# A three-part fused decoder layer on one core: the first step's exponentials move ahead of three score copies, and the weight splitting is spread over later steps

## The chip, the cores and the metric

One core of a Trainium2 chip runs the whole program. The metric is the device time of one execution in microseconds (us); less is better. Engine names are those of the profile: PE is TensorE's matmul row and PEld its weight loads, ACT is ScalarE, DVE is VectorE, POOL is GpSimd, SP is SyncE.

## The reference

```python
x = x + attn(layernorm(x), wq, wk, wv, wo)          # B=4, S=256, H=256
x = x + softmax(scores(ctx, ctx; Wq, Wk) * mask) ...# cross scores weigh the normed x
x = x + expert_layer(layernorm(x))                  # 32 masked ternary experts, top 1

# attn: 16 query heads, 4 key/value heads, head size 128, rotary positions
gate = einsum('bnhd,bshd->bhsn', kmean, q)          # chunks of 32 keys, the best 4 are kept
scores = where(allowed & causal, q @ k.T * scale, -inf)
o = softmax(scores) @ v
return o @ wo
# cross scores: q and k are both projections of ctx, [B, 256, 64]
scores = (ctx @ Wq.T + bq) @ (ctx @ Wk.T + bk).T * 64 ** -0.5 * qc_score
```

The first two lines are abridged; `qc_score` is the normed x of the first sum.

## The kernel before, in words

The attention runs as 4 batches of 8 steps (`body(b, first, last)` on every engine, with `l` the step in the batch; batch 0 has `first` set). A step handles two of the 16 heads. Every engine runs its own list in the order in which the code is written; semaphores tie the lists together.

One step `l` on PE is: scores of step `l`, then the projections (K and Q) for step `l+2`, then the transposes of the probabilities of step `l-1`, the output product of step `l-2`, and `weigh`, the product of probabilities and values of step `l-1`. On ACT it is: `swaps` (half-swapped copies of the new K and Q), the copy `pT` of the transposed probabilities of `l-1`, the four exponentials of step `l`, `product_hi` (a rounded copy of the last product), and the four scalings of the probabilities by the reciprocal sums. On DVE it is: `softmax_max` (the gate, the choice of chunks, and the row minima that the exponentials wait for), `cosines`, `reciprocals`, `ot_lo`, and in the even steps `chunk_sums`. POOL does the rest of the rotation and multiplies one expert's mask by the ternary weights in each step.

Float32 products are made from a rounded high part and a low remainder. Ten weight slices, in the order K, Q0, V, Q1, O0, Q2, Q3, O1, O2, O3 (numbered 0 to 9), are loaded by SP. `split_hi(i)` on ACT writes slice i's high part `w_hi` after its load, and `split_lo(i)` on DVE writes its low part `w_lo` after that high part. PE waits on `w_lo_ready` before the first use of a slice: the projections of step 2 of batch 0 need Q2 (slice 5, so a count of 6), those of step 4 need Q3, and the output products of steps 2, 4, 6 and 8 need O0, O1, O2 and O3. The dictionaries `LATE_HI` and `LATE_LO` say which slice is split at the end of which step of batch 0: on ACT right after the scalings, on DVE right after `ot_lo` and `chunk_sums`. On DVE step 3 then has `norm_stats(1)` and step 4 `norm_apply(1)`, which write the next batch's normed rows; PE transposes those (into `xnT_hi` and `xnT_lo`) in step 5.

Before the steps, PE multiplies the cross scores of all batches into four PSUM banks (`spare`); two of them are the score banks of step 1, and the other two hold the running output `y` and the product `ot`. ACT copies each to `xscore` in the loop over `NT // 2`, and every copy adds 1 to `setup_by_act`, which stands at 4 before them. PE waits for a count of 8 before the scores of step 1.

Of the kernel before, what the change touches and what calls it, by code (L numbers as in the profile page):

```python
# [11 lines left out]
P = 128  # L12
KC = H // P
TT = S // P
NT = B * TT
# [18 lines left out]

SLICES = ["K", "Q0", "V", "Q1", "O0", "Q2", "Q3", "O1", "O2", "O3"]

LATE_HI = {0: 6, 1: 7, 2: 8, 3: 9}
LATE_LO = {0: 5, 1: 6, 2: 7, 3: 8, 4: 9}
XN_UNIT = 2048.0
LAST = B - 1  # L40
RING = 22
# [8 lines left out]
def program(nc, x, ctxT, smask, kmask, wq, wk, wv, wo, xw, ffw, ffscale, masks, tables, consts, causal, out, scratch):  # L50
# [13 lines left out]
    ALU, ACT, AX = mybir.AluOpType, mybir.ActivationFunctionType, mybir.AxisListType  # L64

    with ExitStack() as ctx:
# [30 lines left out]
        probs, pT = pp[:, 0:2], pp[:, 2:4]  # L97
# [39 lines left out]
        last_i = sb("last_i", [P, E_N + 1], i32)  # L137
# [26 lines left out]
        nm = [small[:, 4 * i:4 * i + 4] for i in range(2)]  # L164
        top = small[:, 408:424].rearrange("p (h n) -> p h n", h=2)
        sums = [small[:, 16 + 4 * i:20 + 4 * i] for i in range(2)]
# [22 lines left out]
        sc = banks[:, 2:6]  # L189
# [16 lines left out]
        scores_ready, row_min_ready, exp_ready, probs_ready = sem("scores_ready"), sem("row_min_ready"), sem("exp_ready"), sem("probs_ready")  # L206
        probsT_in_bank, probsT_ready = sem("probsT_in_bank"), sem("probsT_ready")
# [14 lines left out]
        setup_by_pe, setup_by_act, setup_by_dve = sem("setup_by_pe"), sem("setup_by_act"), sem("setup_by_dve")  # L222
# [9 lines left out]
        def use(b, l, name):  # L232

            return PRE + N_USE * b + USE0[l] + USES[l].index(name)
# [8 lines left out]
        def need(eng, s, n):  # L243

            if not isinstance(n, int) or n > 0:
                eng.wait_ge(s, n)
# [183 lines left out]
        def _(act):  # L430
# [4 lines left out]
            def split_hi(i):  # L435
                act.wait_ge(weight_loaded[i], 16)
                nc.scalar.activation(w_hi[:, i, :], raw[SLICES[i]], ACT.Copy).then_inc(w_hi_ready, 1)
# [22 lines left out]
            for i in range(4):  # L460
                act.wait_ge(setup_by_pe, i + 1)
                nc.scalar.activation(xqk[:, i % 2, (i // 2) * 512:(i // 2 + 1) * 512], spare[i][0:CTX, :], ACT.Identity,
                                     bias=xb_sb[:, i % 2:i % 2 + 1]).then_inc(setup_by_act, 1)
            for i in range(NT // 2):
                act.wait_ge(setup_by_pe, 5 + i)
                nc.scalar.activation(xscore[:, 2 * i:2 * i + 2, 0:S], spare[i].rearrange("p (t n) -> p t n", t=2), ACT.Copy,
                                     scale=CTX ** -0.5).then_inc(setup_by_act, 1)
                if i == 0:
                    split_hi(4)
            split_hi(5)  # L470

            def body(b, first, last):
                for l in range(STEPS):
                    v = b * STEPS + l
                    def swaps():
                        if not (last and l >= 6):
                            for name in USES[l]:
                                if name in ("K", "Q"):
                                    i = PRE + ROPE0[l] + (0 if name == "K" or l % 2 else 1)
                                    halves(i, rope(b, l, name), use(b, l, name), bank(l, name), 1 if name == "K" else 2)  # L480
                    if last and l == 2:
                        post_act(b - 1, 3)
                    if not first and not last and l == 7:
                        post_act(b - 1, 6)
                    swaps()
                    if last and l == AT_COLUMNS:
                        act.wait_ge(tl["expert_columns"], 1)
                        nc.scalar.activation(expT[:, 0:4 * P], proj[:, 0], ACT.Copy)
                        nc.scalar.activation(expT[:, 4 * P:NA * P], proj[:, 1, 0:(NA - 4) * P], ACT.Copy).then_inc(tl["expT"], 1)
                    if l == 5 and not last:  # L490
                        act.wait_ge(xnT_in_bank, b + 2)
                        nc.scalar.activation(xnT_hi[:, :, :].rearrange("p k s -> p (k s)"), proj[:, bank(6, "K"), :], ACT.Copy).then_inc(xnT_hi_ready, 1)
                    if not (first and l == 0):
                        act.wait_ge(probsT_in_bank, v)
                        need(act, product_in_bank, v - 1)
                        qq = (l - 1) % 2
                        nc.scalar.activation(pT[:, :, :], sc[:, 2 * qq:2 * qq + 2, 0:384], ACT.Copy).then_inc(probsT_ready, 1)  # L497
                    need(act, probsT_in_bank, v)
                    q = l % 2
                    for h in range(2):  # L500
                        act.wait_ge(row_min_ready, 2 * v + h + 1)
                        nc.scalar.activation(probs[:, h, 0:P], sc[:, 2 * q + h, 0:P], ACT.Exp, bias=nm[q][:, h:h + 1],  # L502
                                             scale=-1.0, accum_out=sums[q][:, h:h + 1])
                        last_i = nc.scalar.activation(probs[:, h, P:384], sc[:, 2 * q + h, P:384], ACT.Exp,  # L504
                                                      bias=nm[q][:, 2 + h:3 + h], scale=-1.0, accum_out=sums[q][:, 2 + h:3 + h])
                    last_i.then_inc(exp_ready, 1)
                    if last and l == AT_LOGITS:
                        post_act(b - 1, 6, proj[:, bank(4, "K"), :])

                    def product_hi():  # L510

                        act.wait_ge(product_in_bank, v)
                        need(act, output_added, v - 1)
                        copy_ot(oT_hi[:, :, :].rearrange("p k s -> p (k s)"), oT_hi_ready)

                    if not (first and l == 0):
                        product_hi()
                    act.wait_ge(recips_ready, v + 1)
                    for h in range(2):
                        nc.scalar.activation(probs[:, h, 0:P], probs[:, h, 0:P], ACT.Copy, scale=rsum[q][:, h:h + 1])  # L520
                        last_i = nc.scalar.activation(probs[:, h, P:384], probs[:, h, P:384], ACT.Copy, scale=rsum[q][:, 2 + h:3 + h])  # L521
                    last_i.then_inc(probs_ready, 1)
                    if first and l in LATE_HI:
                        split_hi(LATE_HI[l])
                    if l == 0:
                        for i, name in enumerate(("V0", "V1")):
                            act.wait_ge(proj_filled, use(b, 0, name) + 1)
                            nc.scalar.activation(values[:, i, :], proj[:, bank(0, name), :], ACT.Copy).then_inc(proj_read_by_act, 1)
                    if last and l == AT_LOGITS:
                        post_act(b - 1, 7)  # L530
                    if not first and not last and l != 6:
                        post_act(b - 1, l)
# [49 lines left out]
        def _(dve):  # L582
# [28 lines left out]
            def split_lo(i):  # L611
                dve.wait_ge(w_hi_ready, i + 1)
                nc.vector.tensor_tensor(w_lo[:, i, :], raw[SLICES[i]], w_hi[:, i, :].bitcast(fp32), ALU.subtract).then_inc(w_lo_ready, 1)  # L613
# [68 lines left out]
            times_cos(1, 1, 2, qt[:, 0])  # L682
            chunk_sums(0, 0)
            times_cos(2, 0, 2, qt[:, 1])
            for i in range(2, 5):
                split_lo(i)

            def ternary():
# [45 lines left out]
            def body(b, first, last):  # L734
                for l in range(STEPS):
                    v = b * STEPS + l
# [38 lines left out]
                    if first and l == 0:  # L775
                        ternary()
                    if first and l in LATE_LO:
                        split_lo(LATE_LO[l])
                    if l == 4 and not last:
                        norm_apply(b + 1)  # L780
                    if not first and not last:
# [272 lines left out]
        def _(pe):  # L1054
# [94 lines left out]
            def weigh(v, g):  # L1149

                pe.wait_ge(probsT_ready, v + 1)
                need(pe, oT_hi_ready, v)
                need(pe, oT_lo_ready, v)
                for h in range(2):
                    mm(ot[:, h * S:(h + 1) * S], values[:, 0, g * D:(g + 1) * D], pT[:, h, 0:S], start=True, stop=False)  # L1155
                    i = mm(ot[:, h * S + P:(h + 1) * S], values[:, 1, g * D:(g + 1) * D], pT[:, h, S:384], start=False, stop=True)  # L1156
                i.then_inc(product_in_bank, 1)
# [20 lines left out]
            def body(b, first, last):  # L1178
                for l in range(STEPS):
# [19 lines left out]
                    if first and l == 0:  # L1199
                        pe.wait_ge(setup_by_dve, 2)  # L1200
                    if first and l == 1:
                        pe.wait_ge(setup_by_act, 8)
                    scores(v, l)
                    if first and l == 0:
                        cross_products()
# [32 lines left out]
                    if not (first and l == 0):  # L1238
                        if not first and not last and l == 7:
                            pe.wait_ge(logits_read, b + 1)  # L1240
                        if last and l == AT_COUNTS:
                            pe.wait_ge(tl["ranked"], 1)
                        if l == 1:
                            pe.wait_ge(proj_read_by_act, use(b, 0, "V1") + 1)
                        weigh(v - 1, ((l - 1) % STEPS) // 2)
                    if last and l == AT_LOGITS:
                        pe.wait_ge(x2T_ready, b)
# [222 lines left out]
```

## Time and profile before

| What | Value |
|---|---|
| Median of 3 runs | 355.44 us (355.08 to 356.62) |
| The profiled execution's own time | 357.4 us |
| Its span, first to last instruction | 355.5 us |
| PE busy | 314.3 us, 88% of the span |
| ACT busy | 227.3 us, 64% |
| DVE busy | 238.5 us, 67% |
| Mean granted TensorE clock | 0.966 of full speed |

The span is the distance from the first to the last recorded instruction; the program's own time has 1.9 us around it. A share of busy time is a mean over stages that have different limits. In the rows of a timeline an instruction's record may begin before the one ahead of it has ended, by up to about 0.1 us.

### The profile page before, as it was taken

Reading aid. Unit: us, or ns where it says so; the run is one execution under the profiler, and the core shown is the slowest. Engines: PE = TensorE matmul, PEld = TensorE weight load, DVE = VectorE, ACT = ScalarE, POOL = GpSimd, SP = SyncE. Lnnn points to the kernel's source line nnn. Section 1 sums busy time; section 2 is a strip of 40 time slices with the busy share of each in tenths; the row PEclk is TensorE's granted clock in tenths of the full one; section 3 lists DMA queues with packets and bytes.
Section 4 is the critical chain, followed back from the end, with each engine's and each line's share of the span. In section 5 each row is a group of like instructions: output and inputs, shape, how many; then the busy total and the mean of one; then the engine's idle time right before and its main releaser. Section 6 shows DMA issues by size and latency. Waiting matters only on the chain.

```text
span 355.5 us, 7219 instructions
## 1 busy us (share of the span) xinstructions
PE 314.3 (88%) x2191; PEld 271.9 (76%) x2192; DVE 238.5 (67%) x872; ACT 227.3 (64%) x619; POOL 186.2 (52%) x192
## 2 busy tenths in 40 slices
PE   8897899899999999999999999957999487578994
PEld 3576798799898888988988898856997385446882
DVE  4667767855467688576777857689488867867052
ACT  3778999678688969786787889666477361210000
POOL 6456576875458756654775584545248901100060
PEclk9999999999999999999999999998899989878998
DMA  7993041515000000000000000000002300000021
GB/s 242 377 365 66 2 83 38 106 21 113 2 0 3 1 0 3 0 0 0 0 0 0 0 2 0 3 2 0 2 22 72 92 0 2 1 0 2 2 79 41
DMA packets 6062, 15.49 MB, mean 44 GB/s; under 512 B 721, under 2 KB 2961, under 8 KB 6033
## 3 DMA queue, kind: packets, MB, share of 16 engines
q0 software_dynamic: 2000, 6.74, 8.3%
q1 hardware_dynamic: 3728, 7.89, 6.3%
q10 hardware_dynamic: 304, 0.49, 0.6%
q8 instruction: 15, 0.25, 0.3%
q14 instruction: 15, 0.11, 0.1%
HBM read 17.46 MB, written 1.86 MB: 54 GB/s over the span
## 4 chain that ended last, share of the span: by engine, by line
PE 52%; DVE 19%; ACT 14%; issue 11%; DMA 2%; DVEq 1%; SPq 0%; ACTq 0%
PE banks L1155 8%; PE banks L1120 8%; PE banks L1137 5%; PE banks L1166 4%; PE banks L1382 4%; PE banks L1327 4%; ACT pp L497 4%; PE banks L1156 3%; PE banks L1126 3%; PE banks L1146 3%; ACT qs L447 3%; PE banks L1135 3%; DMA experts<-in_wq_dram 2%; ACT oT_hi L440 2%; PE banks L1113 2%
## 5 line engine op out<-in xcount | busy, mean ns | idle before, releaser
L323 POOL TENSOR_TENSOR qs<-qs,tab_sb 128x512 f32<-128x512 f32 (+1 forms) x48 | 53.8, 1120 | 50.4 <-ACT qs L447 50.3
L1155 PE MATMUL banks<-pp,values 128*128 128x256 f32 x128 | 42.2, 412 | 10.4 <-ACT pp L497 9.1
L326 POOL TENSOR_TENSOR qs<-qs 128x512 f32<-128x512 f32 x32 | 41.6, 1300 | 9.2 <-DVE qs L584 5.3
L446 ACT ACTIVATE qs<-banks 64x512 f32<-64x512 f32 (+1 forms) x48 | 25.1, 523 | 29.4 <-PE banks L1120 26.2
L1137 PE MATMUL banks<-kt,qs 128*128 128x264 f32 x128 | 43.0, 418 | 0.0
L382 POOL TENSOR_TENSOR experts<-experts,tern_h 128x512 f16<-128x512 f16 (+1 forms) x32 | 39.7, 1244 | 1.8 <-DVE tern_h L697 1.8
L1166 PE MATMUL banks<-w_hi,oT_hi 128*128 128x256 f32 x128 | 39.0, 305 | 0.0
L1166 PE MATMUL banks<-w_lo,oT_hi 128*128 128x256 f32 x128 | 36.2, 283 | 0.0
L1166 PE MATMUL banks<-w_hi,oT_lo 128*128 128x256 f32 x128 | 36.2, 283 | 0.0
L584 DVE TENSOR_TENSOR oT_lo<-banks,oT_hi 128x512 fp32r<-128x512 f32 x32 | 22.0, 688 | 18.3 <-ACT oT_hi L440 18.2
L1146 PE MATMUL banks<-con_all,pp 128*128 128x128 f32 x192 | 27.2, 279 | 6.3 <-ACT pp L521 6.3
L521 ACT ACTIVATE pp<-pp,small 128x256 f32<-128x256 f32 x64 | 32.0, 499 | 0.0
L1155 PEld LDWEIGHTS banks<-pp,values 128*128 128x128 f32 x128 | 20.0, 197 | 14.9 <-ACT pp L497 11.7
L504 ACT ACTIVATE pp<-banks,small 128x256 f32<-128x256 f32 x64 | 30.6, 478 | 0.0
L722 DVE CUSTOM_DVE_ANT_1 banks<-banks,small 128x256 f32<-128x256 f32 x64 | 26.1, 448 | 5.8 <-DVE small L718 5.8
L520 ACT ACTIVATE pp<-pp,small 128x128 f32<-128x128 f32 x64 | 25.2, 394 | 7.4 <-DVE small L727 7.4
L1120 PE MATMUL banks<-xnT_hi,w_hi 128*128 128x256 f32 x128 | 27.1, 293 | 1.8 <-DVE w_lo L613 1.0
L1156 PEld LDWEIGHTS banks<-pp,values 128*128 128x128 f32 x128 | 25.4, 199 | 3.7
L1146 PEld LDWEIGHTS banks<-con_all,pp 128*128 128x128 f32 x192 | 22.1, 144 | 7.4 <-ACT pp L521 7.3
L1135 PE MATMUL banks<-kt,qs 128*128 128x128 f32 x128 | 27.1, 294 | 0.7 <-POOL qs L326 0.7
L497 ACT ACTIVATE pp<-banks 128x768 f32<-128x768 f32 x31 | 25.2, 812 | 2.7 <-PE banks L1146 2.1
L502 ACT ACTIVATE pp<-banks,small 128x128 f32<-128x128 f32 x64 | 23.5, 367 | 4.8 <-DVE small L722 4.6
(223 smaller groups left out, 864.7 us busy)
## 6 DMA issues: line engine op xcount, KB each, us to landing
experts<-in_masks_dram POOLq DMA_DIRECT2D x8, 512.0 KB, 6.9
experts<-in_wq_dram SPq DMA_DIRECT2D x4, 512.0 KB, 13.5
experts<-in_wo_dram SPq DMA_DIRECT2D x2, 512.0 KB, 13.0
spill<-in_wo_dram SPq DMA_DIRECT2D x2, 512.0 KB, 13.3
xscore<-scratch_rows SPq DMA_DIRECT2D x3, 264.0 KB, 3.8
rows<-in_x_dram SPq DMA_DIRECT2D x1, 768.0 KB, 14.1
experts<-in_wk_dram SPq DMA_DIRECT2D x1, 512.0 KB, 4.7
tab_sb<-in_tables_dram SPq DMA_DIRECT2D x1, 512.0 KB, 8.7
```

Of the source, the lines that this page charges most:

```text
L323: nc.gpsimd.tensor_tensor(sw, sw, (sin_sb if width == 1 else sinq_sb)[:, :].unsqueeze(1).to_broadcast([P, width, S]), ALU.mult).then_inc(s ...
L326: nc.gpsimd.tensor_tensor(dst, dst, sw, ALU.add).then_inc(rotation_done, 1)
L382: nc.gpsimd.tensor_tensor(e_ap, e_ap, tern_h[:, :], ALU.mult).then_inc(experts_ready, 1)
L497: nc.scalar.activation(pT[:, :, :], sc[:, 2 * qq:2 * qq + 2, 0:384], ACT.Copy).then_inc(probsT_ready, 1)
L521: last_i = nc.scalar.activation(probs[:, h, P:384], probs[:, h, P:384], ACT.Copy, scale=rsum[q][:, 2 + h:3 + h])
L1120: i = mm(proj[:, bk, h * S:(h + 1) * S], w(f"Q{g}", a)[:, kc * 512 + hh * D:kc * 512 + (hh + 1) * D], (xnT_hi if c == 0 else xnT_lo)[:, kc ...
L1135: mm(bk[:, 0:P], qt[:, q, h, 0:P], kt[:, g % 2, 0:P], start=True, stop=False)
L1137: mm(bk[:, P:P + S + NCH], qt[:, q, h, P:S], kt[:, g % 2, :], start=True, stop=False)
L1146: i = nc.tensor.transpose(sc[:, 2 * q + h, n * P:(n + 1) * P], probs[:, h, n * P:(n + 1) * P], id_sb[:, :])
L1155: mm(ot[:, h * S:(h + 1) * S], values[:, 0, g * D:(g + 1) * D], pT[:, h, 0:S], start=True, stop=False)
L1156: i = mm(ot[:, h * S + P:(h + 1) * S], values[:, 1, g * D:(g + 1) * D], pT[:, h, S:384], start=False, stop=True)
L1166: i = mm(y[:, t, :], (oT_hi, oT_lo)[a][:, h, t * P:(t + 1) * P], w(f"O{l // 2}", c)[:, hh * H:(hh + 1) * H], start=(l == 0 and h == 0 and ...
```

## The change: what it does

In batch 0's step 0 on ACT, the four exponentials come right behind the first of the four `xscore` copies, ahead of the second copy and of the K and Q swaps; the third and fourth copies follow the swaps. PE's wait before the scores of step 1 asks for 6 counts of `setup_by_act`, not 8, and a wait for 8 stands before the first `weigh`. The splitting of slice 4 (O0) leaves the code ahead of the steps, on both engines, for the end of step 0. The high part of slice 5 (Q2) leaves it for the end of step 1, and the high parts of slices 6, 7, 8 and 9 each go one step later. On DVE the low parts of slices 5 and 6 go one step later; those of 7, 8 and 9 stay in their steps.

```diff
-LATE_HI = {0: 6, 1: 7, 2: 8, 3: 9}
-LATE_LO = {0: 5, 1: 6, 2: 7, 3: 8, 4: 9}
+LATE_HI = {0: (4,), 1: (5, 6), 2: (7,), 3: (8,), 4: (9,)}
+LATE_LO = {0: (4,), 1: (5,), 2: (6, 7), 3: (8,), 4: (9,)}
...
-            for i in range(NT // 2):
+            def cross_copy(i):
                 act.wait_ge(setup_by_pe, 5 + i)
                 nc.scalar.activation(xscore[:, 2 * i:2 * i + 2, 0:S], spare[i].rearrange("p (t n) -> p t n", t=2), ACT.Copy,
                                      scale=CTX ** -0.5).then_inc(setup_by_act, 1)
-                if i == 0:
-                    split_hi(4)
-            split_hi(5)
+            cross_copy(0)
...
-                    swaps()
+                    if first and l == 0:
+                        exponentials()
+                        cross_copy(1)
+                        swaps()
+                        cross_copy(2)
+                        cross_copy(3)
+                    else:
+                        swaps()
...
-                    need(act, probsT_in_bank, v)
-                    q = l % 2
-                    for h in range(2):
...
+                    if not (first and l == 0):
+                        need(act, probsT_in_bank, v)
+                        exponentials()
...
                     if first and l in LATE_HI:
-                        split_hi(LATE_HI[l])
+                        for i in LATE_HI[l]:
+                            split_hi(i)
...
-            for i in range(2, 5):
+            for i in range(2, 4):
                 split_lo(i)
...
                     if first and l in LATE_LO:
-                        split_lo(LATE_LO[l])
+                        for i in LATE_LO[l]:
+                            split_lo(i)
...
                     if first and l == 1:
-                        pe.wait_ge(setup_by_act, 8)
+                        pe.wait_ge(setup_by_act, 6)
...
+                        if first and l == 1:
+                            pe.wait_ge(setup_by_act, 8)
                         weigh(v - 1, ((l - 1) % STEPS) // 2)
```

`exponentials()` holds the four instructions that stood in the loop over `h`. How this moves instructions is shown at three places. The first is ACT around step 0 of batch 0; `xscore` are the cross-score copies, `w_hi` the high parts, `qs` the swaps, and `pp,small` the exponentials. Before:

```order
L466 ACTIVATE xscore<-banks 128x2x256
L437 ACTIVATE w_hi<-experts 128x1024
L466 ACTIVATE xscore<-banks 128x2x256 x3
L437 ACTIVATE w_hi<-experts 128x1024
L446 ACTIVATE qs<-banks 64x256
L447 ACTIVATE qs<-banks 64x256
L446 ACTIVATE qs<-banks 64x512
L447 ACTIVATE qs<-banks 64x512
L502 ACTIVATE pp,small<-banks,small 128x128
L504 ACTIVATE pp,small<-banks,small 128x256
```

In the changed kernel the same place on ACT reads:

```order
L468 ACTIVATE xscore<-banks 128x2x256
L482 ACTIVATE pp,small<-banks,small 128x128
L484 ACTIVATE pp,small<-banks,small 128x256
L482 ACTIVATE pp,small<-banks,small 128x128
L484 ACTIVATE pp,small<-banks,small 128x256
L468 ACTIVATE xscore<-banks 128x2x256
L446 ACTIVATE qs<-banks 64x256
L447 ACTIVATE qs<-banks 64x256
L446 ACTIVATE qs<-banks 64x512
L447 ACTIVATE qs<-banks 64x512
L468 ACTIVATE xscore<-banks 128x2x256 x2
L534 ACTIVATE pp<-pp,small 128x128
```

The two `w_hi` rows are gone from here, and the exponentials stand ahead of the swaps and of three of the four copies. The second place is ACT from the end of step 1 into step 2: `oT_hi` is `product_hi`, `pp<-pp,small` are the scalings. Before, the split there is that of slice 7:

```order
L440 ACTIVATE oT_hi<-banks 128x512
L520 ACTIVATE pp<-pp,small 128x128
L521 ACTIVATE pp<-pp,small 128x256
L520 ACTIVATE pp<-pp,small 128x128
L521 ACTIVATE pp<-pp,small 128x256
L437 ACTIVATE w_hi<-experts 128x1024
L446 ACTIVATE qs<-banks 64x256
```

In the changed kernel two splits stand there, those of slices 5 and 6:

```order
L440 ACTIVATE oT_hi<-banks 128x512
L534 ACTIVATE pp<-pp,small 128x128
L535 ACTIVATE pp<-pp,small 128x256
L534 ACTIVATE pp<-pp,small 128x128
L535 ACTIVATE pp<-pp,small 128x256
L437 ACTIVATE w_hi<-experts 128x1024 x2
L446 ACTIVATE qs<-banks 64x256
```

Slice 5's high part has moved from ahead of the steps to behind the scalings of step 1. The third place is DVE from the end of step 2 into `softmax_max` of step 3 (`small<-con_all,banks` is its first row). Before, slice 7's low part stands there:

```order
L727 RECIPROCAL small<-small 128x4
L584 TENSOR_TENSOR oT_lo<-banks,oT_hi 128x512
L658 TENSOR_REDUCE kt<-kt 128x8
L613 TENSOR_TENSOR w_lo<-experts,w_hi 128x1024
L584 TENSOR_TENSOR small<-con_all,banks 128x2x7
```

In the changed kernel the low parts of slices 6 and 7 stand there:

```order
L742 RECIPROCAL small<-small 128x4
L599 TENSOR_TENSOR oT_lo<-banks,oT_hi 128x512
L673 TENSOR_REDUCE kt<-kt 128x8
L628 TENSOR_TENSOR w_lo<-experts,w_hi 128x1024 x2
L599 TENSOR_TENSOR small<-con_all,banks 128x2x7
```

Slice 6's low part has come from step 1. PE's and POOL's lists are the same in both kernels but for the two waits.

## Rows read from the trace of the kernel before

**Rows 1.** The page: span, and busy us (share of the span) with instruction counts.

```profile
span 355.5 us, 7219 instructions
PE 314.3 (88%) x2191; PEld 271.9 (76%) x2192; DVE 238.5 (67%) x872; ACT 227.3 (64%) x619; POOL 186.2 (52%) x192
```

**Rows 2.** The chain that ended last, first 70 us: start us, length us, what.

```profile
23.37 1.22 DVE w_lo L613
...
62.22 1.62 DVE w_lo L613
63.84 1.49 DVE xnrow L627 x2
65.34 0.04 issue
65.38 0.66 PE banks L1063 x4
```

**Rows 3.** Timeline of DVE: start us, length us, instruction, in brackets idle before and releaser.

```profile
6.92 0.82 DVE L627 TENSOR_SCALAR xnrow<-rows,small 128x256 f32<-128x256 f32 x2 [0.72 <-POOL small L317]
...
17.08 3.94 DVE L613 TENSOR_TENSOR w_lo<-experts,w_hi 128x1024 fp32r<-128x1024 f32 x2
...
24.51 0.16 DVE L584 TENSOR_TENSOR small<-con_all,banks 128x14 f32<-128x14 f32 x1
...
26.46 0.14 DVE L722 DVE_READ_ACCUMULATOR2_ANT small<- 128x1 f32 x1
```

**Rows 4.** Timeline of ACT, steps 0 to 2 of batch 0.

```profile
23.24 1.75 ACT L466 ACTIVATE xscore<-banks 128x512 f32<-128x512 f32 x3
...
27.97 0.37 ACT L502 ACTIVATE pp<-banks,small 128x128 f32<-128x128 f32 x1
...
29.93 0.40 ACT L520 ACTIVATE pp<-pp,small 128x128 f32<-128x128 f32 x1 [0.25 <-DVE small L727]
...
40.29 1.05 ACT L437 ACTIVATE w_hi<-experts 128x1024 fp32r<-128x1024 f32 x1
...
47.91 1.05 ACT L437 ACTIVATE w_hi<-spill 128x1024 fp32r<-128x1024 f32 x1
```

**Rows 5.** Timeline of PE, the first projection of step 2.

```profile
39.88 0.22 PE L1138 MATMUL banks<-ct_bf,id_bf 128*128 128x128 bf16 x1
39.91 0.48 PE L1113 MATMUL banks<-xnT_hi,w_hi 128*128 128x256 f32 x2
```

**Rows 6.** Timeline of DVE, the starts of steps 3 and 4.

```profile
49.08 0.16 DVE L584 TENSOR_TENSOR small<-con_all,banks 128x14 f32<-128x14 f32 x1
...
55.54 0.74 DVE L619 BATCH_NORM_STATS2 small<-rows 128x6 f32<-128x256 f32 x2
...
56.59 0.14 DVE L584 TENSOR_TENSOR small<-con_all,banks 128x14 f32<-128x14 f32 x1
```

**Rows 7.** Timeline of ACT, steps 3 and 4: exponentials, split, swap, exponentials.

```profile
51.24 0.37 ACT L502 ACTIVATE pp<-banks,small 128x128 f32<-128x128 f32 x1
...
54.82 1.05 ACT L437 ACTIVATE w_hi<-spill 128x1024 fp32r<-128x1024 f32 x1
...
56.87 0.59 ACT L446 ACTIVATE qs<-banks 64x512 f32<-64x512 f32 x1 [0.21 <-PE banks L1120]
...
58.80 0.36 ACT L502 ACTIVATE pp<-banks,small 128x128 f32<-128x128 f32 x1
```

**Rows 8.** Timeline of POOL, the expert product of step 4.

```profile
62.72 2.13 POOL L382 TENSOR_TENSOR experts<-experts,tern_h 128x512 f16<-128x512 f16 x1
```

**Rows 9.** Windows around PE's idle times: length, busy us per engine, granted clock, DMA.

```profile
63.70:65.40 1.70, 0.06 (x2) 0.02 (x1) 1.70 (x5) 1.18 (x2) 1.70 (x2) 1.00 0.00 0
...
236.10:239.67 3.57, 0.01 (x1) 0.00 (x1) 2.56 (x12) 3.47 (x9) 1.89 (x3) 1.00 0.01 5
...
240.10:243.40 3.30, 3.30 (x13) 2.72 (x12) 3.10 (x9) 2.21 (x9) 1.62 (x2) 0.50 0.00 0
...
246.80:249.00 2.20, 0.04 (x1) 0.05 (x1) 2.20 (x7) 2.17 (x7) 1.31 (x1) 1.00 0.00 0
...
250.30:253.70 3.40, 3.40 (x15) 3.04 (x14) 0.00 (x0) 0.00 (x0) 1.68 (x2) 0.51 0.02 5
```

More of the change, by code:

```diff
@@ L474, in body, with exponentials @@
                     v = b * STEPS + l
+                    q = l % 2
+                    def exponentials():
+                        for h in range(2):
+                            act.wait_ge(row_min_ready, 2 * v + h + 1)
+                            nc.scalar.activation(probs[:, h, 0:P], sc[:, 2 * q + h, 0:P], ACT.Exp, bias=nm[q][:, h:h + 1],
+                                                 scale=-1.0, accum_out=sums[q][:, h:h + 1])
+                            last_i = nc.scalar.activation(probs[:, h, P:384], sc[:, 2 * q + h, P:384], ACT.Exp,
+                                                          bias=nm[q][:, 2 + h:3 + h], scale=-1.0, accum_out=sums[q][:, 2 + h:3 + h])
+                        last_i.then_inc(exp_ready, 1)
                     def swaps():
@@ L497, in body @@
                         nc.scalar.activation(pT[:, :, :], sc[:, 2 * qq:2 * qq + 2, 0:384], ACT.Copy).then_inc(probsT_ready, 1)
-                    need(act, probsT_in_bank, v)
-                    q = l % 2
-                    for h in range(2):
[L501 to L506, printed above, removed]
+                    if not (first and l == 0):
+                        need(act, probsT_in_bank, v)
+                        exponentials()
                     if last and l == AT_LOGITS:
```

## The prediction

> **What bounds the kernel now.** The page comes first: PE is busy for 88% of the span, ACT for 64% and DVE for 67% [rows 1]. A delay of PE therefore has little idle time to vanish into. All edits lie in batch 0, so the chain that ended last, in its first 70 us, is the next view. The reader sees two places where splitting stands on it. At 23.37 us the low part of slice 4 (O0) holds DVE for 1.22 us [rows 2], and only then does softmax_max of step 0 begin, at 24.51 us; DVE had finished the low parts of slices 2 and 3 at 17.08 + 3.94 = 21.02 us [rows 3] and stood waiting for a high part. At 62.22 us the low part of slice 9 (1.62 us) and norm_apply (1.49 us) lead to PE's transposes at 65.38 us [rows 2]. The timelines of ACT, DVE and PE say what waits at the other places. In the kernel before, the splits inside the steps have their high part done about a step before DVE wants it, so only DVE's own 1.2 to 1.7 us count there; the change takes this lead away from most of them.
>
> **Step 0, the gain.** softmax_max of step 0 can start at 21.02 instead of 24.51 us, 3.5 us sooner. Its first row minimum comes 26.46 + 0.14 - 24.51 = 2.1 us after its start [rows 3], so near 23.1 us, and the exponentials then run beside PE's cross products and K and Q projections, which nothing here makes faster. ACT's Q swap still waits for PE and ends by 27.97 us at the latest [rows 4]. Behind it stand two copies instead of the exponentials. Three copies took 1.75 us [rows 4], so two take 1.17, and the scalings start near 29.1 instead of 29.93 us [rows 4]. Either side still has one split behind the scalings. **ACT is ahead by 0.8 us.** At nothing the gain would be 0, and if the Q swap came 0.15 us earlier it would be about 1.0; I take 0.8 to 0.9. The exponentials' 3.5 us are mostly not a gain, because they lead into the wait for PE's Q projection. The relaxed wait (6 for 8) changes nothing by itself: the last of the four copies ended at 23.24 + 1.75 = 24.99 us [rows 4] and ends by 29.1 now, ahead of the scores of step 1 in both.
>
> **Step 2, the first loss.** PE's projections of step 2 need Q2's low part. Before, the K projection followed the scores without a break: last score product at 39.88, first projection at 39.91 us [rows 5]. Now Q2's high part stands behind ACT's scalings of step 1. These ended at 40.29 us, where the next instruction starts [rows 4], already later than PE wanted the result. With the 0.9 us gained they end near 39.4. The high part takes 1.05 us [rows 4], the low part 1.22 [rows 2], handoffs about 0.03 each: PE starts at 41.7 instead of 39.91 us. **That is +1.8 us**, with PE idle from about 39.91 - 0.9 = 39.0 to 41.7. If the gain at step 0 were nothing it would be +2.7; if 1.0, +1.7. Queued behind PE's wait are K, Q, the transposes of step 1, output 0 and weigh 1, and ACT's swaps and pT wait for these. No cover is left for it.
>
> **Step 3, DVE late.** The delayed split is now a link in each step: scalings, high part, low part, softmax_max, exponentials. Before, ACT's scalings of step 2 ended at 47.91 [rows 4] and the exponentials of step 3 began at 51.24 [rows 7], 3.33 us later. Now slice 7's high part (1.05) and low part (1.22), and 2.1 us to the row minimum, lie between, less 0.1 of overlap: 4.25 us. **That is +0.9**, together +2.7. Slice 6's low part is not in this: its high part is ready and DVE was idle there waiting.
>
> **Step 4, the same again.** Scalings of step 3 ended at 54.82, exponentials of step 4 began at 58.80 [rows 7]: 3.98 us. Now come 1.05, 1.22, norm_stats with 56.59 - 55.54 = 1.05 [rows 6], and 2.1, less the overlaps: 5.25 us. **That is +1.3**, together +4.0. The 0.21 us that ACT idled before the Q swap [rows 7] lies beside this and saves nothing at the exponentials.
>
> **Step 5.** From exponentials to the end of the scalings took 54.82 - 51.24 = 3.6 us in step 3 [rows 7]. In step 4 the exponentials now begin at 58.80 + 4.0 = 62.8, so the scalings end and slice 9's high part starts near 66.4; it is ready at 67.5 us. Low part and norm_apply follow. Alone they take 1.22 and 0.82 us [rows 2, 3], so PE's transposes would start at 69.5, +4.1. Before, they took 1.62 and 1.49 [rows 2] beside a POOL product that lasted 2.13 us [rows 8]; with those durations it would be 70.7, +5.3. POOL's product should start near 67.0 now, so part of this remains. I take 70.0: **+4.6 in all**. The Trainium skill, SBUF — State Buffer, "Who interferes with whom", has VectorE (with two SBUF inputs) and GpSimd exclude each other for a whole instruction; with that rule the low part would begin only behind POOL's product, and the sum would be near +4.7, against +4.1 without it.
>
> **The clock.** PE now has two long idle stretches: 2.7 us at step 2, and at step 5 one of 3.8 us, from the end of the Q projection (63.70 before [rows 9], and 2.5 later, since the swap ahead of it takes +2.7 less ACT's 0.21 of idle) to 70.0. In the trace a stretch of 3.57 us was followed by 3.30 us at 0.50 of full speed, which is 1.2 GHz, and one of 2.20 us by 3.40 us at 0.51; one of 1.70 us was not followed by a fall [rows 9]. A full fall costs 3.40 x 0.49 = 1.65 us where PE is the path. Both new stretches are longer than one that was followed by a fall. Bounds are 0 and 3.3. Part of the low time will lie where ACT or DVE is the path, and the first may not fall, so I take **+1.5**. The Trainium skill, TensorE: Matmul & The Clock Gate, "What's actually happening", says that the default is the throttled state and that activity releases it; by that rule both stretches speak against this change.
>
> **The sum.** +1.8 +0.9 +1.3 +0.6 +1.5 = +6.1 us. The gain of step 0 is inside the first term. The profiled span would be 355.5 + 6.1 = 361.6, its own time about 2 more; the median before is 355.44, so I predict 361.5 us. Behind step 5 the lists are the same in both kernels and every engine has shifted, so I count nothing given back there.
>
> **The rivals.**
> - **The clock stays whole** (0.15). The stretches fall so that no low stretch follows; for it speaks the 1.70 us case. 355.4 + 4.6 = 360.0.
> - **Only the wait of step 2** (0.08). PE is so late that the high parts of 7, 8 and 9 are hidden behind its other work. Against it: ACT had only 0.21 us of idle in step 4 [rows 7]. 355.4 + 1.8 = 357.2; with a fall of the clock 358.9.
> - **Faster** (0.04). Q2's low part is not late because ACT's scalings of step 1 end much sooner: the 3.5 us of the exponentials reach them, not 0.9. It decides at 40.29 - 39.91 + 2.3 = 2.7 us: if ACT were ahead by more than that at the end of step 1, PE would not wait and the time would be 355.4 - 2.7 = 352.7. Against it stands PE, whose Q projection ACT's swap awaits.
> - **No change** (0.03): waits move, but a later wait that was there before, such as that at 65.38 us, takes them up, 355.4 to 356.5. Against it: that wait is itself behind the late split.
>
> **How the numbers follow.** My forecast, with at least one fall of the clock, holds 0.70; its own range is 360.3 to 363.6 (4.1 + 0.8 to 5.0 + 3.2). The whole range reaches down to 358.8, which takes in the whole clock and some hiding, and up to 363.9 with both falls and POOL's contention. A measurement can tell about 0.5% (1.8 us) from no change. Slower by more than that: 0.70 + 0.15 + most of 0.08 = 0.92. Within: 0.04. Faster: 0.04.
>
> **What the profile after would show.** Step 0: softmax_max starts near 21.0, scalings near 29.1. Step 2: PE idles before its K projection, released by DVE's w_lo, until about 41.7. Steps 3 and 4: DVE's w_lo waits for ACT's w_hi, and ACT's exponentials wait for DVE. Step 5: PE's transposes of the normed rows near 70 to 72. Windows behind the idle stretches show 0.5. I would be wrong if ACT reached slice 5's high part before 37.7 us, or if PE's first projection of step 2 showed no wait for w_lo.

## The result and the profile after

The changed kernel takes 363.69 us (median of 6, 362.33 to 365.26) against 355.64 us before (median of 6, 355.08 to 356.62). The ratio is 1.023, with a 95% interval of 1.0206 to 1.0253: it is 8.1 us slower, where +6.1 was predicted: 2.2 us above the predicted 361.5, inside the whole range (358.8 to 363.9) by 0.2 us, and 0.1 above the forecast's own range, which ended at 363.6. The recorded execution took 362.52 us with a span of 360.6 us, one of the faster half; the recorded one of before was, at 357.4 us, slower than its median. So the two spans (5.1 us apart) say less than the medians, and the places in batch 0 are compared below. One offset belongs to that. The first copy of the cross scores, which stands ahead of every moved instruction, starts 0.3 us sooner after than before, in the same place of ACT's list:

```profile
21.80 0.60 ACT L466 ACTIVATE xscore<-banks 128x512 f32<-128x512 f32 x1 [1.99 <-PE banks L1092]
...
21.51 0.60 ACT L468 ACTIVATE xscore<-banks 128x512 f32<-128x512 f32 x1 [1.99 <-PE banks L1108]
```

Most of this 0.3 us arises between 8 and 12 us, where ACT waits for weights to land (0.50 us before, 0.34 after, for the slice that it splits at 9.65 and 9.43 us). It is not the change's: over the thirteen traces of this document that first copy starts anywhere from 21.08 to 22.05 us. "With the first copies laid together" below means that this offset is taken out.

The page after answers to [rows 1]: the busy times are the same within 1 us, and the span is longer. Nothing works longer; something waits.

```profile
span 360.6 us, 7219 instructions
PE 314.5 (87%) x2191; PEld 272.5 (76%) x2192; DVE 237.7 (66%) x872; ACT 227.4 (63%) x619; POOL 185.4 (51%) x192
```

DVE's timeline after, at the places of [rows 3] and [rows 6] (start us, length us, in brackets the idle time before and its releaser):

```profile
20.74 0.16 DVE L599 TENSOR_TENSOR small<-con_all,banks 128x14 f32<-128x14 f32 x1
...
40.09 1.23 DVE L628 TENSOR_TENSOR w_lo<-experts,w_hi 128x1024 fp32r<-128x1024 f32 x1 [1.63 <-ACT w_hi L437]
...
50.48 1.22 DVE L628 TENSOR_TENSOR w_lo<-experts,w_hi 128x1024 fp32r<-128x1024 f32 x1 [0.17 <-ACT w_hi L437]
...
58.34 1.23 DVE L628 TENSOR_TENSOR w_lo<-spill,w_hi 128x1024 fp32r<-128x1024 f32 x1 [1.63 <-ACT w_hi L437]
...
67.24 1.68 DVE L628 TENSOR_TENSOR w_lo<-spill,w_hi 128x1024 fp32r<-128x1024 f32 x1 [1.30 <-ACT w_hi L437]
68.84 1.88 DVE L642 TENSOR_SCALAR xnrow<-rows,small 128x256 f32<-128x256 f32 x2
```

Each late low part (slices 5, 7, 8, 9) now waits for its high part. Slice 7's waits only 0.17 us, because DVE splits slice 6 in that time. softmax_max of step 0 starts at 20.74 us, 3.8 us sooner (3.5 with the first copies laid together). ACT's timeline after, at the places of [rows 4] and [rows 7], shows where this arrives:

```profile
28.63 0.40 ACT L534 ACTIVATE pp<-pp,small 128x128 f32<-128x128 f32 x1
...
39.01 1.99 ACT L437 ACTIVATE w_hi<-experts 128x1024 fp32r<-128x1024 f32 x2
...
53.78 0.37 ACT L482 ACTIVATE pp<-banks,small 128x128 f32<-128x128 f32 x1 [1.01 <-DVE small L737]
...
62.68 0.37 ACT L482 ACTIVATE pp<-banks,small 128x128 f32<-128x128 f32 x1 [1.52 <-DVE small L737]
```

The scalings of step 0 start at 28.63 us, 1.3 us sooner (1.0 with the first copies laid together); the exponentials of steps 3 and 4 wait for DVE's row minimum. PE's timeline shows three waits, at steps 2, 4 and 5:

```profile
41.37 0.51 PE L1129 MATMUL banks<-xnT_hi,w_hi 128*128 128x256 f32 x2 [2.55 <-DVE w_lo L628]
...
61.21 0.70 PE L1171 MATMUL banks<-pp,values 128*128 128x256 f32 x2 [0.86 <-ACT pp L517]
...
70.77 1.12 PE L1079 MATMUL banks<-con_all,xnrow 128*128 128x128 f32 x4 [4.78 <-DVE xnrow L642]
```

In windows of the trace (length, busy us of PE, PEld, DVE, ACT, POOL, granted clock, DMA), the recorded execution has the full clock behind the wait of step 2, and 0.50 of full speed, which is 1.2 GHz, behind that of step 5:

```profile
41.40:44.80 3.40, 3.40 (x29) 3.40 (x30) 2.20 (x13) 1.72 (x4) 1.43 (x2) 1.00 0.00 0
...
71.00:74.20 3.20, 3.20 (x16) 3.20 (x16) 2.84 (x14) 1.59 (x4) 0.00 (x0) 0.50 1.05 211
```

The next product of probabilities and values on PE (the first row from the kernel before, the second from the changed one) shows what this costs. From the transposes of step 5 to it there are 67.91 - 65.38 = 2.53 us before and 74.92 - 70.77 = 4.15 us after, 1.6 us more for the same work:

```profile
67.91 0.59 PE L1155 MATMUL banks<-pp,values 128*128 128x256 f32 x2
...
74.92 0.59 PE L1171 MATMUL banks<-pp,values 128*128 128x256 f32 x2
```

### The profile page after: what moved, and what is told of

It is laid out like the page before. It is cut to its first block, busy times and chain, and to the rows that moved or that the text cites. A ratio compares the mean times of both kernels' runs of the same rounds, so it can differ in the third digit from the quotient of the medians.

```text
span 360.6 us, 7219 instructions
## 1 busy us (share of the span) xinstructions
PE 314.5 (87%) x2191; PEld 272.5 (76%) x2192; DVE 237.7 (66%) x872; ACT 227.4 (63%) x619; POOL 185.4 (51%) x192
## 4 chain that ended last, share of the span: by engine, by line
PE 49%; DVE 19%; ACT 17%; issue 11%; DMA 2%; DVEq 1%; POOL 0%; SPq 0%; ACTq 0%
PE banks L1136 7%; PE banks L1171 7%; PE banks L1182 5%; PE banks L1400 4%; PE banks L1153 4%; PE banks L1345 3%; ACT pp L517 3%; PE banks L1172 3%; PE banks L1162 3%; PE banks L1142 3%; ACT qs L447 2%; DMA experts<-in_wq_dram 2%; PE banks L1151 2%; ACT oT_hi L440 2%; ACT pp L535 2%
## 5 line engine op out<-in xcount | busy, mean ns | idle before, releaser
L1171 PE MATMUL banks<-pp,values 128*128 128x256 f32 x128 | 41.2, 404 | 11.1 <-ACT pp L517 9.9
L1182 PE MATMUL banks<-w_hi,oT_hi 128*128 128x256 f32 x128 | 39.8, 311 | 0.0
L382 POOL TENSOR_TENSOR experts<-experts,tern_h 128x512 f16<-128x512 f16 (+1 forms) x32 | 38.7, 1212 | 1.4 <-DVE tern_h L712 1.4
L1171 PEld LDWEIGHTS banks<-pp,values 128*128 128x128 f32 x128 | 19.9, 195 | 15.7 <-ACT pp L517 12.5
L599 DVE TENSOR_TENSOR qs<-banks,tab_sb 128x512 f32<-128x512 f32 x32 | 21.9, 686 | 8.9 <-ACT qs L447 8.9
```

The source lines that it names most:

```text
L382: nc.gpsimd.tensor_tensor(e_ap, e_ap, tern_h[:, :], ALU.mult).then_inc(experts_ready, 1)
L599: return nc.vector.tensor_tensor(out_, a, b_, op)
L1182: i = mm(y[:, t, :], (oT_hi, oT_lo)[a][:, h, t * P:(t + 1) * P], w(f"O{l // 2}", c)[:, hh * H:(hh + 1) * H], start=(l == 0 and h == 0 and ...
```

## The experiments

Two questions were open: which of the moved pieces makes the time, and how much of the 8.1 us is the clock. Labels of lines below differ by a few from kernel to kernel. Ratios are against the kernel before on the same chip.

**Slice 5's high part early.** It is split behind the value copies of step 0, where ACT idles; in the changed kernel its next instruction there is

```profile
33.38 0.59 ACT L446 ACTIVATE qs<-banks 64x512 f32<-64x512 f32 x1 [1.34 <-PE banks L1136]
```

```diff
-LATE_HI = {0: (4,), 1: (5, 6), 2: (7,), 3: (8,), 4: (9,)}
+LATE_HI = {0: (4,), 1: (6,), 2: (7,), 3: (8,), 4: (9,)}
...
                             nc.scalar.activation(values[:, i, :], proj[:, bank(0, name), :], ACT.Copy).then_inc(proj_read_by_act, 1)
+                        if first:
+                            split_hi(5)
```

> The changed kernel with one edit: slice 5's high part is split on ACT behind the two value copies of step 0, where ACT idles 1.34 us, instead of at the end of step 1. Theory A (each late high part is a link of its own; the clock adds to it): the 2.55 us wait of PE at step 2 goes, the ones at steps 3, 4 and 5 stay. PE's transposes of step 5 come about 2.7 us earlier than the 70.8 us of the changed kernel; the granted clock still falls behind them. Median 363.7 - 2.7 - about 1 (no second fall in half the runs) = 360.0. Theory B (the order of the score copies costs the time, the splits only shift it): 363 or more. Theory C (the step 2 wait is hidden behind DVE's later lateness): 362.5 or more.

Measured: 361.15 us, ratio 1.0142 (1.0108 to 1.0176). The time falls by about 3 us by the ratios, but the chain moved less than expected: PE's transposes of step 5 are at 69.07 us, 1.7 us sooner and not 2.7. The waits of PE say why:

```profile
39.66 0.50 PE L1131 MATMUL banks<-xnT_hi,w_hi 128*128 128x256 f32 x2 [0.82 <-DVE w_lo L630]
...
69.07 1.11 PE L1081 MATMUL banks<-con_all,xnrow 128*128 128x128 f32 x4 [4.77 <-DVE xnrow L644]
```

With the high part ready, the low part itself is late: it stands behind ot_lo in DVE's step 1, and PE waits 0.82 us for it. In the kernel before, it stood a whole step earlier. The expectation had not counted this second half of the move. The low clock behind the wait of step 5 is there again, and here it lasts longer: 73.82 - 69.07 = 4.75 us from the transposes to the weigh product. Theories B and C fall.

**Low parts one step behind their high parts.**

```diff
-LATE_LO = {0: (4,), 1: (5,), 2: (6, 7), 3: (8,), 4: (9,)}
+LATE_LO = {0: (4,), 1: (5,), 2: (6,), 3: (7,), 4: (8,), 5: (9,)}
```

> The changed kernel with one edit: the low parts of slices 6, 7, 8, 9 are split in steps 2, 3, 4, 5, one step behind their high parts, so DVE finds each high part ready; slice 5 stays late. Theory A: step 2 still waits (+1.5 us against the kernel before), steps 3 and 4 add nothing, the step 5 idle time is 1.7 us or less and no fall of the clock follows it; a fall behind step 2 in about half of the runs. Median 355.6 + 1.5 to 2.5 = 357.1 to 358.1. Theory B: 363. If the clock is not part of it (rival), the gain against the changed kernel is only the 3.9 us of the chain: 359.8.

Measured: 357.11 us, ratio 1.0035 (1.0009 to 1.0062). PE's waits at steps 2 and 5 are now:

```profile
41.75 0.51 PE L1129 MATMUL banks<-xnT_hi,w_hi 128*128 128x256 f32 x2 [2.54 <-DVE w_lo L628]
...
67.05 0.66 PE L1079 MATMUL banks<-con_all,xnrow 128*128 128x128 f32 x4 [1.43 <-DVE xnrow L642]
```

The wait of step 2 is untouched and the later lateness is gone, with the long idle time and the low clock behind it. With the first copies laid together (21.92 us here), the transposes of step 5 are 4.1 us sooner than in the changed kernel. The low parts of slices 7, 8 and 9, each asked for in the step in which its high part is made, are the larger share of the loss: about 6.9 us (1.0230 - 1.0035, of 355.6). Of these, 4.1 + 1.6 = 5.7 us are found in the traces; where the rest lies they don't show.

**Both edits together.** The two diffs above in one kernel.

> Both edits together: slice 5's high part in step 0, the low parts of 6 to 9 one step behind their high parts. The order of exponentials and copies is that of the changed kernel. Theory A: only the gain of step 0 is left, 1.2 us at step 2 in the trace of the changed kernel (first weigh product at 35.55 against 36.83 us). Median 355.6 - 1.2 = 354.4, faster than the kernel before. Theory B: near 363. If the gain of step 0 is taken up by a later wait: 355.6.

Measured: 356.01 us, ratio 1.002 (0.9997 to 1.0044), no difference that can be told, and not the 354.4 of theory A. The trace gives PE's first projection of step 2 at 40.15 us with the same wait of 0.82 us, and the transposes of step 5 at 65.44 against 65.38 us before. Its first copy of the cross scores starts at 22.01 us, so step 2 begins 18.14 us behind that copy against 18.11 before. So all of the loss is gone, and the gain of step 0 is spent on the low part of slice 5. The two edits by themselves gave back 3.1 and 6.9 us by the ratios, together 7.5 (1.0230 - 1.002); each of these carries about 1 us of the intervals, so how they overlap is not resolved.

**PE kept busy in its two long waits.** Idle products fill them; every wait and every split is as in the changed kernel.

```diff
+            def keep_busy(to, n):
+                for _ in range(n):
+                    mm(to, idle_bf[:, 0:P], idle_bf, start=True, stop=True)
...
+                if isinstance(b, int) and b == 0 and l == 2 and name == "K":
+                    keep_busy(proj[:, bk, :], 9)
+                    pe.wait_ge(w_lo_ready, 6)
...
-                            if first:
+                            if first and not (l == 2 and name == "K"):
                                 pe.wait_ge(w_lo_ready, SLICES.index(f"Q{g}") + 1)
...
-                        pe.wait_ge(normed_rows_ready, b + 2)
...
+                        if first:
+                            keep_busy(proj[:, bank(6, "K"), :], 18)
+                        pe.wait_ge(normed_rows_ready, b + 2)
```

> The changed kernel with idle products on PE in its two long waits: 9 bf16 products of 512 columns ahead of the wait for slice 5's low part in step 2, 18 ahead of the wait for the normed rows in step 5, about 2 and 3.9 us, written to a free projection bank and overwritten. All else as in the changed kernel, so the waits end when they did. Theory A with the clock: no fall at steps 2 and 5, the runs lie in one group, median 363.7 - 1.6 (step 5, every run) - 1.0 (step 2, half the runs) = 361.1, and PE's work behind step 5 at the full clock. Rival (the clock has no part, the waits are all): 363.7 or a little more.

Measured: 361.39 us (360.64 to 362.11), ratio 1.0161 (1.0132 to 1.0189), 2.3 to 2.5 us less than the changed kernel, though PE does 27 products more:

```profile
38.87 2.11 PE L1096 MATMUL banks<-post 128*128 128x512 bf16 x9
41.58 0.51 PE L1137 MATMUL banks<-xnT_hi,w_hi 128*128 128x256 f32 x2 [0.60 <-DVE w_lo L628]
...
66.06 4.06 PE L1096 MATMUL banks<-post 128*128 128x512 bf16 x18
71.00 0.66 PE L1079 MATMUL banks<-con_all,xnrow 128*128 128x128 f32 x4 [0.89 <-DVE xnrow L642]
```

The dependent work starts when it did (41.58 and 71.00 against 41.37 and 70.77 us), and the four transposes take 0.66 us in place of 1.12. The clock is whole behind both waits:

```profile
41.60:45.00 3.40, 3.40 (x29) 3.40 (x30) 2.22 (x14) 1.71 (x4) 1.41 (x2) 1.00 0.03 5
...
71.00:75.00 4.00, 4.00 (x32) 3.89 (x33) 3.27 (x16) 3.02 (x10) 0.46 (x1) 1.00 1.02 204
```

From the transposes to the weigh product it is 73.53 - 71.00 = 2.53 us, as before. The rival without the clock falls. What is left of the loss is the chain alone: 5.7 us by the ratio (0.0161 of 355.6), and the transposes of step 5 are 5.7 us later than before with the first copies laid together.

**More traces of the changed kernel.** Is the second half of the clock's cost behind step 2?

> The changed kernel unaltered, for another trace. Its six executions lie in two groups: near 362.5 us at a mean clock of 0.967, and near 364.8 at about 0.952. The recorded one is of the first group. Theory A1: in the second group the clock also falls behind PE's 2.55 us wait of step 2, and the window from 41 to 45 us shows about 0.5. Theory A2: step 2 never falls, and the second group differs in the falls after 230 us, which the kernel before has too.

> The changed kernel unaltered, a second further trace; as the first: A1 gives about 0.5 behind the wait of step 2 in an execution near 364.8 us, A2 gives the full clock there.

> The changed kernel unaltered, a third further trace; as the first two: A1 gives about 0.5 behind the wait of step 2 in an execution near 364.8 us, A2 gives the full clock there.

Measured: 363.11, 363.92 and 364.03 us, one execution each, on a chip on which the kernel before took 354.45 us in its one execution. In all three the clock is low behind the wait of step 2. The first of them, the window behind step 2 and PE's two first instructions behind the waits of steps 4 and 5:

```profile
41.40:44.80 3.40, 3.38 (x16) 3.38 (x17) 2.40 (x14) 0.76 (x2) 0.73 (x1) 0.53 0.00 0
```

```profile
41.42 0.80 PE L1129 MATMUL banks<-xnT_hi,w_hi 128*128 128x256 f32 x2 [2.54 <-DVE w_lo L628]
...
62.65 0.70 PE L1171 MATMUL banks<-pp,values 128*128 128x256 f32 x2 [0.86 <-ACT pp L517]
...
72.22 1.11 PE L1079 MATMUL banks<-con_all,xnrow 128*128 128x128 f32 x4 [4.79 <-DVE xnrow L642]
```

The wait is the same 2.54 us; from it to the weigh product of step 4 it is 62.65 - 41.42 = 21.23 us here and 61.21 - 41.37 = 19.84 where the clock held: 1.4 us for one low stretch. The other two give 1.2 and 1.5 us (21.05 and 21.33). So the clock can fall behind step 2, and A2, which has it never fall there, is refuted. That the group near 364.8 us is the one with this fall is not shown: none of these three lies in it, and 363.11 us is near the other. The clock also falls at several places after 230 us, in both kernels, and not the same ones each time.

**The order of step 0 alone**, with all splits where the kernel before has them.

```diff
-LATE_HI = {0: (4,), 1: (5, 6), 2: (7,), 3: (8,), 4: (9,)}
-LATE_LO = {0: (4,), 1: (5,), 2: (6, 7), 3: (8,), 4: (9,)}
+LATE_HI = {0: (6,), 1: (7,), 2: (8,), 3: (9,)}
+LATE_LO = {0: (5,), 1: (6,), 2: (7,), 3: (8,), 4: (9,)}
...
             cross_copy(0)
+            split_hi(4)
...
                         cross_copy(3)
+                        split_hi(5)
...
-            for i in range(2, 4):
+            for i in range(2, 5):
                 split_lo(i)
```

> The order of step 0 alone: exponentials behind the first copy, then copy, swaps, two copies, with all splits where the kernel before has them (slice 4's high part behind the first copy, slice 5's behind the last). softmax_max of step 0 still waits for slice 4's low part, so the row minimum comes near 26.5 us and the K and Q swaps stand behind exponentials that end near 28.3. Theory A: swaps end about 3 us later than the 27.95 of the kernel before, the scalings start about 3.5 to 4 us later, so the time is 357.5 to 359.5. Theory B (the order is harmless and only the splits cost): 355.3.

Measured: 360.53 us, ratio 1.0145 (1.0113 to 1.0177), 5 us slower, beyond the expected 359.5. In its ACT timeline the exponentials wait for slice 4's splits, with the swaps behind them, and PE waits for what the swaps hand on:

```profile
26.32 0.37 ACT L483 ACTIVATE pp<-banks,small 128x128 f32<-128x128 f32 x1 [3.30 <-DVE small L739]
```

```profile
29.92 0.70 PE L1144 MATMUL banks<-w_hi,xnT_hi 128*128 128x512 f32 x2 [3.57 <-DVE kt L601]
```

This wait, too, is followed by a low clock (0.66 as the mean from 30 to 35 us), which the expectation left out. With the first copies laid together its trace is 3.4 us late at the weigh product of step 1 and still 3.4 at the transposes of step 5; where the rest of the 5 us lies was not traced.

**The splits alone**, with the order of step 0 of before: the kernel before with the two new dictionaries, without the two early high parts, and `range(2, 4)` for the early low parts.

> The splits alone: the split lists of the changed kernel with the order of step 0 of the kernel before (swaps ahead of the exponentials, all copies ahead of both). Theory A: the waits of steps 2, 3, 4 and 5 are all there, and the step 0 gain is almost whole, because it comes from slice 4 and 5 leaving ACT and DVE there: the third and fourth copy now stand ahead of the swaps, but PE's Q projection is waited for anyway. Median 363.7, within 0.5 of the changed kernel. If the order of the exponentials is worth something of its own: 364.5 or more.

Measured: 364.69 us, ratio 1.0262 (1.0227 to 1.0297). The intervals of this and of the changed kernel overlap, so the medians don't settle it; the traces do. The scalings of step 0 start at 30.17 us and PE's projection of step 2 at 42.88:

```profile
30.17 0.40 ACT L517 ACTIVATE pp<-pp,small 128x128 f32<-128x128 f32 x1 [0.24 <-DVE small L725]
```

```profile
42.88 0.50 PE L1112 MATMUL banks<-xnT_hi,w_hi 128*128 128x256 f32 x2 [2.54 <-DVE w_lo L611]
```

The first copy of the cross scores starts at 22.05 us here and at 21.80 before, so with these first copies laid together the scalings are where they were (29.92 against 29.93) and nothing is gained. The expectation that the gain comes from the splits leaving was wrong. Neither half gains: the order alone loses 5 us, the splits alone gain nothing at step 0, and both together gain 1.0 us there.

**The splits past step 4.** From "both edits together", with the high parts of 8 and 9 in steps 4 and 5 and their low parts in steps 5 and 6.

```diff
-LATE_HI = {0: (4,), 1: (6,), 2: (7,), 3: (8,), 4: (9,)}
-LATE_LO = {0: (4,), 1: (5,), 2: (6,), 3: (7,), 4: (8,), 5: (9,)}
+LATE_HI = {0: (4,), 1: (6,), 2: (7,), 4: (8,), 5: (9,)}
+LATE_LO = {0: (4,), 1: (5,), 2: (6,), 3: (7,), 5: (8,), 6: (9,)}
```

> The changed order of step 0, slice 5's high part in step 0, high parts of slices 8 and 9 in steps 4 and 5, low parts of 5 to 7 in steps 1 to 3 and of 8 and 9 in steps 5 and 6. So no split stands ahead of norm_apply in step 4. The kernel before has 1.62 us of a low part there, on the chain into PE's transposes, and PE waits 1.64 us for them. Theory A: PE's wait for the normed rows goes or falls under 0.3 us, the step 2 wait of 0.8 us for slice 5's low part stays. Median 355.6 + 0 - 1.4 = 354.2, 0.3 to 0.5% faster than the kernel before. Rival: the splits moved to steps 5 and 6 stand on the chain there as well, 355.5.

Measured: 353.69 us, ratio 0.9962 (0.9933 to 0.9992), faster than both kernels. With the first copies laid together, the transposes of step 5 come 1.4 us sooner than in the kernel before. The low part on the chain of [rows 2] is gone, and PE's 1.64 us of waiting at step 5 is 0.20:

```profile
63.40 0.65 PE L1081 MATMUL banks<-con_all,xnrow 128*128 128x128 f32 x4 [0.20 <-DVE xnrow L644]
```

**Slice 5's low part in DVE's gap.** The same kernel, and in step 1 this low part stands ahead of the reciprocals, for which DVE waits in the run before:

```profile
36.74 0.18 DVE L744 RECIPROCAL small<-small 128x4 f32<-128x4 f32 x1 [1.01 <-ACT pp L484]
```

```diff
-LATE_LO = {0: (4,), 1: (5,), 2: (6,), 3: (7,), 5: (8,), 6: (9,)}
+LATE_LO = {0: (4,), 2: (6,), 3: (7,), 5: (8,), 6: (9,)}
...
+                    if first and l == 1:
+                        split_lo(5)
                     reciprocals(v, l)
```

> As the run with the splits past step 4, and slice 5's low part is split in step 1 ahead of the reciprocals, where DVE idles about 1.0 us, instead of behind ot_lo. Theory A: PE's wait of 0.8 us for it at step 2 goes and the 1.2 us gained at step 0 arrive at step 2. Median 354.2 - 0.8 = 353.4 to 353.9. Rival: the low part (1.14 us) makes the reciprocals and the scalings late and gives nothing: 354.2.

Measured: 352.99 us, ratio 0.9951 (0.9919 to 0.9983). Its first projection of step 2 follows the scores without a wait, so the 0.82 us are gone from the trace:

```profile
39.14 0.48 PE L1133 MATMUL banks<-xnT_hi,w_hi 128*128 128x256 f32 x2
```

Its transposes of step 5 come 41.14 us behind the first copy of the cross scores, against 42.18 in the run before it, so the trace has the gain of step 0 there. The intervals of the two runs overlap, so their times are not told apart.

## Why the prediction was right, and which terms were off

**Step 0.** Predicted: scalings near 29.1 us, 0.8 to 0.9 gained. Measured: 28.63 us, 1.3 sooner, or 1.0 with the first copies laid together. Right. That it takes both edits at once was not in the prediction, which spoke of the splitting alone as what holds DVE.

**Step 2.** Predicted: PE waits for w_lo until 41.7 us, +1.8. Measured: until 41.37 us, +1.5, or +1.7 with the first copies together. Right. What the prediction did not say is that slice 5 had lost two things, the early high part and the early low part; the first experiment found the second, 0.82 us.

**Steps 3 and 4.** Predicted +2.7 and +4.0 in all at the exponentials. Measured: 53.78 against 51.24 and 62.68 against 58.80 [rows 7], +2.5 and +3.9, or +2.8 and +4.2 with the first copies together. Right.

**Step 5.** The term of +0.6 was mis-sized. PE's transposes came at 70.77 against 65.38 us, +5.4, or +5.7 with the first copies together, where 70.0 and +4.6 were predicted. So the term measured +1.5 (5.7 less the 4.2 of step 4). The low part took 1.68 us and norm_apply 1.88. Alone they take 1.22 and 0.82, and the 70.0 allowed 0.5 us on top of these; it was 1.5. Even the bound of 70.7, +5.3, which used the rows of before, was passed. In POOL's timeline of the changed kernel a product lies beside the first and a rotation beside the second:

```profile
66.68 1.15 POOL L382 TENSOR_TENSOR experts<-experts,tern_h 128x512 f16<-128x512 f16 x1
...
68.94 1.29 POOL L323 TENSOR_TENSOR qs<-qs,tab_sb 128x512 f32<-128x512 f32 x1
```

The prediction counted the first and not the second. That these two lengthened DVE's work is read from the traces; no run took them away. What speaks for it is that slice 8's low part, of the same size and with no POOL product beside it, took 1.23 us in this same trace, and that the order matters: where a low part starts first, it keeps its 1.22 us and the product beside it takes 2.01 us (at 31.55 and 31.78 us) instead of 1.15. By the Trainium skill (SBUF — State Buffer, "Who interferes with whom") an instruction of GpSimd that comes first holds the ports it shares with VectorE to its end; the trace fits it in that norm_apply, 0.82 us alone [rows 3], took 1.88.

**The clock.** The term of +1.5 was mis-sized, by about as much as that of step 5. The fall behind step 5 cost 4.15 - 2.53 = 1.6 us in the recorded execution, so it alone is the whole +1.5; the fall behind step 2, seen in three traces of four, adds 1.2 to 1.5 where it comes. The run with the idle products removed both and gave back 2.3 to 2.5 us. The prediction had both falls, at 1.65 us each, and took half of the 3.3 because ACT and DVE would hide part and the first might not come. The second reason held. The first did not: at step 5 the full price was paid, as PE is the path behind its own wait. The price is not fixed either: in two of the six traces with this wait (the run with slice 5's high part early and one of the further traces) the low clock lasted 6.8 us instead of 3.4 and cost 2.1 to 2.2 us. The Trainium skill (TensorE: Matmul & The Clock Gate, "What's actually happening") says that activity releases the throttle. The run agrees: filling the waits with products of no use kept the clock.

**The sum.** 5.7 at the transposes, 1.6 for the fall behind them, and 0.7 to 1.0 for the other (1.4 in half to three quarters of the executions, an estimate) gives 8.0 to 8.3 us against 8.1 measured. Both mis-sized terms were too small, and nothing made up for them; only the room that the range left for two full falls took the median in. Three of the six executions (364.48, 364.56 and 365.26 us) lie above the range, so it was partly luck that the median does not. The rival "only the wait of step 2" is refuted by ACT's waits for DVE in steps 3 and 4 and PE's 4.78 us at step 5; "faster" and "no change" by the medians. "The clock stays whole" is refuted at step 5. The idle products made its case: 361.39 us, where the prediction gave it 360.0, as the chain was 5.7 and not 4.6 us longer.

## What to carry to other kernels

Work moved out of a busy stretch has two ends, its producer and its consumer: a step taken from both a high part and its low part keeps the distance between them, and a step taken from the high part alone turns a hidden split into a link of every step's chain. Look for the slot in the row of waits and not at the end of a step: ACT's 1.3 us behind the value copies and DVE's 1.0 us ahead of the reciprocals took the two splits of slice 5 without a wait of PE. A long wait on PE can cost more than its length. Here the one of 2.5 us brought 1.2 to 1.5 us of low clock in three traces of six, the one of 4.8 us brought 1.4 to 2.2 us in all six, and idle products into a free bank are a cheap way to measure how much.

## What the runs showed of the hardware that was not expected

The same wait of 2.54 us was followed by the low clock in three traces of the changed kernel and not in the recorded one, nor in those of the two other kernels that have it (the low parts one step later, and the splits alone). So whether a wait of this length is followed by a fall differs between executions of one program. The wait of 4.8 us was followed by a fall in every trace that has it, except where it was filled. Where the clock fell in batch 0, it stayed low for about 3.4 us, and in two traces for 6.8.

Later waits, which every kernel here has, behave in the same way. One of 3.57 us, which ends between 237 and 249 us, had a low clock in it or right behind it in nine of the thirteen traces and not in the other four, among them the recorded one of the changed kernel. So a kernel's time spreads without the two long waits of batch 0 too: the changed kernel's six executions lie within 2.9 us, and so do the six of the run with the splits past step 4, which has neither. The 1.5 us of the run with idle products is therefore no proof that these two waits make the spread.
